# Batch-wise stage boundaries and dummy TensorE matmuls in an eight-stage transformer kernel

### What does this kernel compute?

```python
    x = x + _L0_xattn_ref(_layernorm(x), ctx, ...)   # linear attention, 16 heads
    x = x + _L0_ffn_ref(_layernorm(x), ...)          # ternary weights, relu squared
    x = x + _L1_xattn_ref(_layernorm(x), ctx, ctx, mask, ...)   # one head
    x = x + _L1_ffn_ref(_layernorm(x), ...)          # 8 experts, top 2
    x = x + _L2_xattn_ref(ctx, _layernorm(x), ctx, mask, ...)   # 16 heads of 8
    x = x + _L2_ffn_ref(_layernorm(x), ...)          # soft mixture, 16 experts, 64 slots
    x = x + _L3_xattn_ref(_layernorm(x), ctx, ctx, ...)         # 16 heads of 8
    x = x + _L3_ffn_ref(_layernorm(x), ...)          # nearest of 8 experts

    def _L1_ffn_ref(x, Wg, gamma, beta, W1, b1, W2, b2):
        scores = xf @ Wg
        w, idx = jax.lax.top_k(scores, K)
        w = jax.nn.softmax(w, axis=-1)
        xhat = (xf - mu) * jax.lax.rsqrt(var + EPS)
        normed = xhat[None, :, :] * gamma[:, None, :] + beta[:, None, :]
        h = jax.nn.relu(jnp.einsum('end,edf->enf', normed, W1) + b1[:, None, :])
        out = jnp.einsum('enf,efd->end', h, W2) + b2[:, None, :] + xf[None, :, :]
        cw = jnp.sum(w[..., None] * jax.nn.one_hot(idx, E, dtype=w.dtype), axis=1)
        y = jnp.einsum('ne,end->nd', cw, out)
```

### What does the change do?

At every boundary the norm now signals batch by batch, and TensorE transposes each batch as it comes (turned). In the expert stages MH is made before AN; in m2 AN is no longer made; in m1 the transposes of AN, their copy and the scores stand behind the first matmuls of expert 0. X is loaded first, and the context by ScalarE's queue. Dummy fp16 matmuls of 128x128 by 128x512, whose result nobody reads (warm), are put before the transposes of a2, a3, m2 and m3 (14 each), before the projection (2) and the selection (4) of an attention, before each pair of score banks in its loop (2 for each bank, 8 pairs in an attention) and before its tail (6).

```diff
...
-per("mn", mv=4, rs=2, xn=1, xh=1, xh_ps=1)
+per("mn", mv=4, rs=2, xh=NB, xh_ps=1)
+per("my", xn=NB)
...
             def rstd(v, fam, j=0):
 
-                pool.wait_ge(sem[f"{fam}_mv"], v(f"{fam}_mv", 3 * j + 3))
+                if fam == "mn":
+                    pool.wait_ge(sem["mn_mv"], v("mn_mv", 3))
+                    pool.tensor_tensor(MF[:, 1, :], MF[:, 0, :], EXPO[:, 0:NB], ALU.pow).then_inc(sem["mn_rs"], 1)
+                pool.wait_ge(sem[f"{fam}_mv"], v(f"{fam}_mv", 4 if fam == "mn" else 3 * j + 3))
                 pool.tensor_tensor(ARS[:, :], AVE[:, :], EXPO[:, 0:NB], ALU.pow).then_inc(sem[f"{fam}_rs"], 1)
-
-            def rstd_twice(v):
-
-                pool.wait_ge(sem["mn_mv"], v("mn_mv", 4))
-                pool.tensor_tensor(MF[:, 1, :], MF[:, 0, :], EXPO[:, 0:NB], ALU.pow).then_inc(sem["mn_rs"], 1)
...
             def m1():
                 v = turn("m1")
                 rstd(v, "mn")
-                rstd_twice(v)
 
                 pool.wait_ge(*ready("w1l", 1))
                 gain(1)
                 for s in range(M1N):
                     if s == 3:
-                        pool.wait_ge(sem["mn_xh"], v("mn_xh", 1))
+                        pool.wait_ge(sem["my_xn"], v("my_xn", NB))
...
+            act.dma_start(CT[:, :, :], t["ct"]).then_inc(loaded["ct"], 16)
...
                     if s == 4:
-                        act.wait_ge(sem["m1_xn_ps"], v("m1_xn_ps", 1))
-                        copy(ANT[:, :, :], bank4(0), "m1_xht")
...
+                        if (e, c) == (0, 1):
+                            act.wait_ge(sem["m1_xn_ps"], v("m1_xn_ps", 1))
+                            copy(ANT[:, :, :], bank4(0), "m1_xht")
...
                 dve.wait_ge(sem[f"{fam}_mv"], v(f"{fam}_mv", 3 * j + 2))
-                dve.tensor_scalar(AVE[:, :], AMV[:, :, 1], LN_EPS, None, ALU.add).then_inc(sem[f"{fam}_mv"], 1)
                 if fam == "mn":
 
                     dve.tensor_scalar(MF[:, 0, :], AMV[:, :, 1], 1.0 + eps, eps * LN_EPS, ALU.mult,
                                       ALU.add).then_inc(sem["mn_mv"], 1)
+                dve.tensor_scalar(AVE[:, :], AMV[:, :, 1], LN_EPS, None, ALU.add).then_inc(sem[f"{fam}_mv"], 1)
 
             def norm(v, fam, j, x):
 
-                dve.wait_ge(sem[f"{fam}_rs"], v(f"{fam}_rs", j + 1))
+                dve.wait_ge(sem[f"{fam}_rs"], v(f"{fam}_rs", 2 if fam == "mn" else j + 1))
                 for b in range(NB):
-                    last = dve.tensor_scalar(AN[:, b, :], x[:, b, :], AMV[:, b, 0:1], ARS[:, b:b + 1], ALU.subtract, ALU.mult)
-                last.then_inc(sem[f"{fam}_xn"], 1)
+                    dve.tensor_scalar(AN[:, b, :], x[:, b, :], AMV[:, b, 0:1], ARS[:, b:b + 1], ALU.subtract,
+                                      ALU.mult).then_inc(sem["my_xn" if fam == "mn" else f"{fam}_xn"], 1)
...
-            def head(s, v, x, eps, prev, k):
+            def head(s, v, x, eps, prev, k, alone=True):
 
                 if s == 0:
                     dve.wait_ge(sem[prev], k)
                     stats(v, "mn", 0, x, eps)
                 if s == 2:
-                    norm(v, "mn", 0, x)
-                    dve.wait_ge(sem["mn_rs"], v("mn_rs", 2))
+                    dve.wait_ge(sem["mn_rs"], v("mn_rs", 1))
                     for b in range(NB):
-                        last = dve.tensor_scalar(MH[:, b, :], x[:, b, :], AMV[:, b, 0:1], MF[:, 1, b:b + 1],
-                                                 ALU.subtract, ALU.mult)
-                    last.then_inc(sem["mn_xh"], 1)
+                        dve.tensor_scalar(MH[:, b, :], x[:, b, :], AMV[:, b, 0:1], MF[:, 1, b:b + 1], ALU.subtract,
+                                          ALU.mult).then_inc(sem["mn_xh"], 1)
+                    if alone:
+                        norm(v, "mn", 0, x)
...
+                    head(s, v, x, LN_EPS, "at_done", 1, alone=False)
...
+            def turned(k, src, name, first):
+
+                for b in range(NB):
+                    pe.wait_ge(sem[name], first + b)
+                    last = pe.transpose(bank(k, 128 * b, 128 * b + 128), src[:, b, :], IDN)
+                return last
+
+            def warm(k, n):
+
+                for _ in range(n):
+                    mm(bank(k), SELX[:, SEL_QH, 0, :], SELX[:, SEL_QH, :, :], start=True, stop=True)
...
-                after("xn", 1)
-                inc(flip(1, AN), "xn_ps")
+                inc(turned(1, AN, "a1_xn", 1), "xn_ps")
...
-                after("xn")
-                flip(0, AN).then_inc(sem["at_xn_ps"], 1)
+                warm(4, 14)
+                turned(0, AN, "at_xn", v("at_xn", 1)).then_inc(sem["at_xn_ps"], 1)
+                warm(3, 2)
                 after("xnt")
                 mm(bank(1), BDA[:, :] if stage == "a2" else late("q3"), ANT[:, :, :], start=True, stop=True).then_inc(sem["at_q_ps"], 1)
 
+                warm(5, 4)
                 after("ql")
...
                         if u >= 2:
                             after("exp", 2 * (u - 2) + 2)
+                        for dst in banks:
+                            warm(dst, 2)
...
                     outputs(u)
+                warm(2, 6)
                 after("on", 2 * NB)
                 flip(0, OB).then_inc(sem["at_ot_ps"], 1)
...
-                        pe.wait_ge(sem["mn_xn"], v("mn_xn", 1))
-                        flip(0, AN).then_inc(sem["m1_xn_ps"], 1)
-                        pe.wait_ge(sem["mn_xh"], v("mn_xh", 1))
-                        flip(1, MH).then_inc(sem["mn_xh_ps"], 1)
-                    if s == 5:
-                        after("xht", 1)
+                        turned(1, MH, "mn_xh", v("mn_xh", 1)).then_inc(sem["mn_xh_ps"], 1)
+                    if s == 11 + 1:
+                        turned(0, AN, "my_xn", v("my_xn", 1)).then_inc(sem["m1_xn_ps"], 1)
+                    if s == 11 + 3:
+                        after("xht", 2)
                         for b in range(NB):
                             last = mm(bank(2, E1 * b, E1 * b + E1), ANT[:, b, :], WGT, start=True, stop=True)
...
                     pe.wait_ge(sem["m2_" + name], v("m2_" + name, k))
                 for s in range(M2N):
                     if s == 0:
-                        pe.wait_ge(sem["mn_xh"], v("mn_xh", 1))
-                        flip(0, MH).then_inc(sem["mn_xh_ps"], 1)
+                        warm(5, 14)
+                        turned(0, MH, "mn_xh", v("mn_xh", 1)).then_inc(sem["mn_xh_ps"], 1)
...
                         pe.wait_ge(*ready("cents", 1))
                     if s == 3:
-                        pe.wait_ge(sem["mn_xh"], v("mn_xh", 1))
-                        flip(1, MH).then_inc(sem["mn_xh_ps"], 1)
+                        warm(5, 14)
+                        turned(1, MH, "mn_xh", v("mn_xh", 1)).then_inc(sem["mn_xh_ps"], 1)
...
-            load("ct", CT[:, :, :])
+            load("x", X[:, :, :])
             load("early", EAR[:, :])
-            load("x", X[:, :, :])
             load("rows", ROW[:, :])
...
```

More of the change, by code:

```diff
@@ L79, in per @@
         PER[f"{stage}_{name}"] = n
-per("a1", mv=9, rs=3, xn=3, xn_ps=3, xnt=3, xb=1, kv_ps=2, k=2, vv=1, kexp=1, kn=3, q_ps=1, q=3, exp=1, qk=3,
+per("a1", mv=9, rs=3, xn=3 * NB, xn_ps=3, xnt=3, xb=1, kv_ps=2, k=2, vv=1, kexp=1, kn=3, q_ps=1, q=3, exp=1, qk=3,
     kvs_ps=2, qt_ps=1, kvm=1, qt=1, num_ps=2, o=3, ot_ps=1, ot=1, proj_ps=1, x=2, h_ps=4, relu=4, sq=4, dn_ps=1,
     v1_ps=1, v1_sb=1, t_ps=1, t_sb=1, s_ps=1, nm=2, p=1, pt_ps=1, pt=1, pv_ps=1, done=1)
-per("at", mv=3, rs=1, xn=1, xn_ps=1, xnt=1, xb=1, q_ps=1, qh=1, ql=1, qx_ps=NK, qe=NK // 2, qf=NK // 2, s1_ps=NB * NJ, mx=NB * (NJ + 1),
+per("at", mv=3, rs=1, xn=NB, xn_ps=1, xnt=1, xb=1, q_ps=1, qh=1, ql=1, qx_ps=NK, qe=NK // 2, qf=NK // 2, s1_ps=NB * NJ, mx=NB * (NJ + 1),
     mxt_ps=NB, nh=NB, nm=NB, s2_ps=UNITS, exp=2 * UNITS, etl=UNITS - LAST, etd=LAST, pv_ps=UNITS, on=2 * NB, ot_ps=1, ot=1, proj_ps=1, done=1)
-per("mn", mv=4, rs=2, xn=1, xh=1, xh_ps=1)
+per("mn", mv=4, rs=2, xh=NB, xh_ps=1)
+per("my", xn=NB)
 per("m1", xx=1, xn_ps=1, xht=2, xlo=1, sc_ps=1, top=22, e2=1, cw_ps=1, cwt=1, cb_ps=E1, cbc=E1, ring=4 * E1,
@@ L94 @@
     silu=2 * E3, sg=2 * E3, hm=2 * E3, high=2 * E3, low=2 * E3, dn_ps=2 * E3, yt=1, y_ps=1, out=1, stored=1)
-RUN = dict(a2=dict(at=0), a3=dict(at=1), m1=dict(mn=0), m2=dict(mn=1), m3=dict(mn=2))
+RUN = dict(a2=dict(at=0), a3=dict(at=1), m1=dict(mn=0, my=0), m2=dict(mn=1), m3=dict(mn=2, my=1))
 CHUNK, PIECE = 2048, 512
@@ L414, in _ @@
             pool.wait_ge(loaded["rows"], 16)
-            pool.wait_ge(sem["a1_xn"], 1)
+            pool.wait_ge(sem["a1_xn"], NB)
             pool.tensor_tensor(X[:, :, :], X[:, :, :], BC[:, BP0, :].unsqueeze(1).to_broadcast([128, NB, D]),
@@ L478, in attention @@
                 rstd(v, "at")
-                pool.wait_ge(sem["at_xn"], v("at_xn", 1))
+                pool.wait_ge(sem["at_xn"], v("at_xn", NB))
```

(10 more changed lines are left out.)

### Where does the old version spend its time?

One profiled execution on the slowest core, in us unless ns is written; L12 is line 12 of the kernel. 1 busy time (PEld: TensorE's weight loads), 2 busy tenths in 40 slices (PEclk: granted clock), 3 DMA queues, 4 the chain that ended last, 5 costly groups with the idle time before them and its releaser, 6 DMA issues.

```text
span 403.1 us, 5466 instructions; the slowest of 8 cores (398.7 to 403.1 us)
## 1 busy us (share of the span) xinstructions
PE 306.8 (76%) x2015; PEld 190.3 (47%) x2015; DVE 212.2 (53%) x489; ACT 194.0 (48%) x400; POOL 127.1 (32%) x130
## 2 busy tenths in 40 slices
PE   3779996597999935679738877899936586379994
PEld 3558474453344412245533663688832365233441
DVE  1697744456467772433445872333332663448982
ACT  1320316338678831054604968788812584105552
POOL 2424641340000002045211763454510281304552
PEclk9955598659899985655555999999985555559997
DMA  8970000150355500000000000000000000000000
GB/s 241 311 259 2 0 0 2 52 156 1 108 206 208 208 0 2 0 2 3 2 1 0 0 2 0 2 2 0 3 0 0 2 3 0 0 2 0 2 1 26
DMA packets 3361, 18.22 MB, mean 45 GB/s; under 512 B 639, under 2 KB 895, under 8 KB 1799
## 3 DMA queue, kind: packets, MB, share of 16 engines
q1 hardware_dynamic: 3335, 17.87, 13.3%
HBM read 17.61 MB, written 0.26 MB: 44 GB/s over the span
## 4 chain that ended last, share of the span: by engine, by line
PE 47%; DVE 23%; ACT 12%; issue 6%; DMA 6%; POOL 5%; POOLq 0%; SPq 0%; ACTq 0%; DVEq 0%
PE PS L1312 5%; DVE MA L1077 5%; PE PS L1314 4%; PE PS L1313 4%; DMA AA<-in_split 4%; PE PS L1307 4%; DVE AN L866 2%; POOL ARS L394 2%; PE PS L1626 2%; ACT MA L768 2%; PE PS L1523 2%; PE PS L1516 2%; PE PS L1738 2%; POOL MA L458 2%; DMA X<-in_x 2%
## 5 line engine op out<-in xcount | busy, mean ns | idle before, releaser
L394 POOL TENSOR_TENSOR ARS<-AVE,EXPO 128x4 f32<-128x4 f32 x8 | 8.2, 1020 | 117.3 <-DVE AVE L856 91.4
L488 POOL TENSOR_TENSOR MA<-MA 120x1024 f16<-120x1024 f32 x12 | 25.5, 2126 | 48.0 <-ACT MA L678 47.9
L1626 PE MATMUL PS<-MA,W 128*128 128x512 f32 x64 | 33.2, 608 | 0.0
L1077 DVE TENSOR_REDUCE MA<-PS 128x4 f32<-128x480 f32 x32 | 19.5, 651 | 18.4 <-PE PS L1532 18.4
L539 POOL TENSOR_TENSOR MA<-MA 128x512 f16<-128x512 f32 x16 | 18.5, 1157 | 27.9 <-ACT MA L824 27.9
L699 ACT ACTIVATE MA<-PS,B1P 128x512 f32<-128x512 f32 x32 | 21.9, 684 | 10.0 <-PE PS L1626 5.8
L550 ACT ACTIVATE MA<-PS 128x512 f32<-128x512 f32 (+3 forms) x29 | 14.6, 503 | 23.8 <-PE PS L1504 15.8
L550 ACT ACTIVATE ANT<-PS 128x512 f32<-128x512 f32 x9 | 5.4, 595 | 36.7 <-PE PS L1307 36.6
L672 ACT ACTIVATE MA<-PS 120x1024 f32<-120x1024 f32 x16 | 16.4, 1024 | 13.4 <-PE PS L1544 13.1
L1307 PE MATMUL PS<-EAR,AN 128*128 128x128 f32 x36 | 9.4, 413 | 16.6 <-DVE AN L866 15.2
L1196 DVE SCALAR_TENSOR_TENSOR MA<-PS,BUS,MA 128x256 f32<-128x256 f32 x16 | 7.7, 484 | 18.4 <-ACT MA L745 18.4
(11 more groups left out here) (364 smaller groups left out, 942.8 us busy)
## 6 DMA issues: line engine op xcount, KB each, us to landing
AA<-in_split SPq DMA_DIRECT2D x9, 1024.0 KB, 5.9
W<-in_w SPq DMA_DIRECT2D x2, 2048.0 KB, 18.3
MA<-in_mid SPq DMA_DIRECT2D x1, 1216.0 KB, 9.6
SELX<-in_select SPq DMA_DIRECT2D x1, 512.0 KB, 16.4
ROW<-in_rows SPq DMA_DIRECT2D x1, 449.0 KB, 6.8
EAR<-in_early SPq DMA_DIRECT2D x1, 384.0 KB, 5.4
X<-in_x SPq DMA_DIRECT2D x1, 256.0 KB, 6.2
LAT<-in_late SPq DMA_DIRECT2D x1, 256.0 KB, 16.1
```

What stands on the lines that cost most here:

```text
L488: pool.tensor_tensor(ETL[u % 3][0:S2], ET[u % 2][0:S2], ETH[u % 3][0:S2], ALU.subtract).then_inc(sem["at_etl"], 1)
L1077: dve.tensor_reduce(MX[:, b, NK * j:NK * j + NK], bank(n % 2, 0, NK * S2).rearrange("p (h k) -> p h k", h=NK), AX.X, ALU.max, negate=True) ...
L1626: mm(bank((4, 0)[(e - 1) % 2]), W2[:, e - 1, c, :], HID[:, c, :], start=(c == 0), stop=(c == 3)).then_inc(sem["m1_dn_ps"], 1)
```

### What were the times without the change?

| | |
|---|---|
| time, median of 3 runs | 405.05 us (403.25 to 405.4) |
| profiled execution, its time | 404.93 us |
| its span on the slowest core | 403.1 us (cores 398.7 to 403.1) |
| PE busy | 306.8 us (76%) |
| DVE, ACT, POOL busy | 212.2, 194.0, 127.1 us |
| mean granted TensorE clock, per core | 0.752 to 0.778 |

### Faster or slower?

Run time went up by 0.58%.

The changed kernel takes 407.78 us (median of 20 runs), the kernel before 404.42 us: a ratio of 1.0058, interval 1.0035 to 1.0081. It is 0.6% slower, where 380 us was forecast.

The account below looks back on a forecast made before the run. Around the change a dependency chain, not one engine's throughput, was taken to bound the kernel. 405 minus 12 (boundaries, X) minus 14.5 (clock) gave 378.5, stated as 380 us, range 369 to 393.

Parts of the forecast that it names:

- Boundaries by batch and X first: Stage boundaries, expert heads, m1 and load order: 5 us from transposes, 3.3 from AN, 2 in m1, 1.5 from X; together 12.
- X first: Start of the kernel: loading X first in the queue saves 1.5 us.
- m1: Expert stage m1: one set of transposes, a 0.6 us copy and the scores leave the way, saving 2 us.
- the prediction had named it and allowed 1.5 us for it: In m1, converters and weight transfers absorb some head savings, so 378.5 us was stated as 380.
- Dummies in the heads: Stage heads at 2.4 GHz: 3 us saved per attention head, 2.7 for m2's logits, 2 in m3's head.
- the clock would survive the wait of 4.4 us: Attention head: fourteen dummies fill the 4.4 us wait with 0.02 busy, so 2.4 GHz was expected to survive.
- m2: Expert stage m2: the logits halve at 2.4 GHz, saving 2.7 us of 5.47.
- Tails: Attention tails: the output projection halves at 2.4 GHz, saving 1.4 us per tail.
- The loop of a2: Masks and scores at 2.4 GHz return 1.2 us per half-batch, dummies take 0.85: net 0.35 by eight, 3 us saved.
- The loop of a3: Without masks, the dummies cost more than they return: 2 us lost.
- The way to slower that was named: Both loops stay at 1.2 GHz; 16 half-batches carry 1.7 us of dummies, 27 against some 19 saved: 413 us.
- "slower": Whole kernel: the outcome that the change makes it slower, given a chance of 0.04.

### Why was the prediction wrong?

**The main cause.** The dummies in the loop of a3, the last attention, cost 13.0 us of the slowest core's time (394.75 us without them, 407.78 with them). This one term nearly cancels what the rest of the change gives. They stand in TensorE's queue behind its wait for VectorE's row maxima and ahead of the scores that VectorE waits for next. TensorE takes its queue in order here (dummies from 310.51 to 312.39 us, the scores from 312.39), so the eight dummies of each batch, in groups of 1.89 and 1.71 us, are links of the chain, and a batch takes 8.27 us instead of 4.74. On the three slowest cores that is 10 us in the loop and, with the dummies of the last batch, 3.6 in the tail. That their place matters, and not only their amount, is shown by a kernel with the same 144 dummies, the loops' ones issued ahead of that wait: 389.21 us. There the first batch with dummies took 6.04 us at the same 1.2 GHz, 2.2 us less. The amount is not free even so: that kernel's loop of a3 is 19.8 us, against 17.7 without dummies.

**Boundaries by batch and X first: right in kind, forecast 12 us, measured 5.8.** With no dummy at all the changed kernel took 398.91 us against 404.73. On the median core a2's head went from 15.1 to 13.7 us, m2 from 90.8 to 89.3, a3's head from 14.1 to 13.3, m3 from 58.8 to 56.9: 5.6 us in all. a1 went from 76.9 to between 74.5 and 75.9 us in the kernels with the new order of loads, but it took 75.8 us in a kernel with the old order too (the kernel before with loop dummies), so of the 1.5 us forecast for X first little is shown. The step that was mis-sized most is m1: 2 us forecast there, besides its shares of the transposes and of the norm AN, and the stage stayed at 70.1 to 70.7 us (70.7 before), although its expert matmuls started 6.1 instead of 8.0 us after the statistics. The chain through m1 has three transfers of later weights in it (6.11, 5.55 and 5.61 us after; 5.70, 5.92 and 5.72 before), and its end is set by them and by their conversion. That last point is read from the chain and not tested; the prediction had named it and allowed 1.5 us for it.

**Dummies in the heads: right in kind, forecast 10.7 us (13.5 with the two tails at 1.4 each), measured 8.15.** With dummies in the heads of the four stages only, the kernel took 390.76 us, against 398.91 with none. a2's head falls from 13.7 to 11.1 us, a3's from 13.3 to 10.7, m2 from 89.3 to 88.1, m3 from 56.9 to 55.4. The forecast was that the clock would survive the wait of 4.4 us before a2's transposes. It did not: it had been at 0.50 through all of that wait, and in the changed kernel it was 0.50 as the dummies began and 1.00 from 150 us on, in time for the projection (1.14 us instead of 2.09). The size was off in m2: the logits fell from 5.47 to 2.83 us where they were on the chain, and the stage gained 1.2, since more of ScalarE's exponentials came onto the chain behind them. In the changed kernel itself the heads gave less: a3's projection took 1.99 to 2.09 us on all eight cores, against 1.14 on six of eight with dummies in the heads only, and m2 gained nothing on the median core.

**Tails: the sign was wrong, forecast 2.8 us gained, measured 2.1 lost** (392.88 us with the tails' dummies, 390.76 without). The forecast was a halved output projection, at 2.4 GHz. The six dummies ran at 1.2 GHz, 2.58 us, partly on the chain, and the projection behind them stayed at 2.07 us.

**The loop of a2: forecast 3 us gained, measured none.** Taking its dummies out while a3's were already out moved the time from 394.75 to 392.88 us, within the intervals of both, and the loop took 27.9 us in either case on the median core. The prices were right: masks at 0.41 and 0.43 instead of 0.98 and 0.85 us, dummies at 0.86. At 2.4 GHz a batch took 7.61 instead of 8.17 us, 0.28 for each half where 0.35 was forecast. But in the first batch with dummies the first half ran at 1.2 GHz; that batch took 9.61 us, 1.4 more than before, and ate the gain of the others.

**The loop of a3: forecast 2 us lost, measured 13.0. This is the step that failed.** The sum took four dummies at 0.85 us for each half of a batch, the price at 2.4 GHz, and let faster scores pay most of it back. The clock did not hold: on the slowest core it was 1.00 as the loop began, TensorE was busy for 0.77 of 4 us in the first batch, and from 308 us to the end of the loop the clock was 0.50. The dummies took 1.71 to 1.89 us for each half, and no faster scores paid for them. The way to slower that was named had it right for this loop (1.7 us in each half at 1.2 GHz) and wrong for a2's; "slower" was given a chance of 4%. The page of the Trainium skill "TensorE: Matmul & The Clock Gate", section "Part 1: The HAM clock gate", has activity release the throttled clock; it also gives N divided by 1.2 GHz as the spacing of matmuls at the throttled clock, 427 ns at 512 columns. The trace agrees with the second: 1.71 us for four. As to the first, the clock did come back under the dummies of a2's head, but not in the loop of a3 on this core: the granted clock stood at 0.50 with TensorE busy for 9.34 of 10 us, 2048 dummy columns in each half included.

Added up, 404.4 - 5.8 - 8.15 + 2.1 + 1.9 + 13.0 = 407.5 us, with 407.8 measured. That is no test of the terms: each is the step from one kernel to the next in one order of taking parts out, and only the two measurements of the kernel before (404.42 and 404.73) do not cancel. In another order the terms could differ.

**What stays open.** Why the clock stays at 1.2 GHz through most of a3's loop, and not of a2's, was not tested. On all eight cores it was 1.00 as a3's loop began and 0.50 from 4 us later. Five of eight had it back for a part of that loop (0.77 to 0.88 in one stretch of 10 us) and three did not, in the same execution of the same program. With the dummies ahead of the wait all eight had it back.

### What carries over to other kernels?

A dummy matmul that is to raise the clock belongs before TensorE's wait, not after it: behind the wait it delays the very product that the other engine is waiting for, and it costs double when the clock has not risen (1.71 us for four, against 0.86). Price each group of dummies at 1.2 GHz first, and keep it only where the chain of waits has an idle stretch that long, or where the matmuls behind it are long enough to pay for it (here the heads, not the loop of a3 and not the tails; a2's loop gained 5.5 us once its dummies stood ahead of the wait). And when several parts are changed together, time each place by itself: here 14 us of gain lay hidden under 17 us of loss.

### What was not expected of the hardware?

A nearly busy TensorE did not get the fast clock in these traces: 0.50 granted at 9.34 of 10 us busy in a3's loop, while a2's loop with masks and the same dummies got 0.88 at 21.35 of 28 us busy, and in the kernel before it was 1.00 in m2 at 2.14 of 3. Here the busy share of the profile did not tell which clock was granted. The cores of one execution differed too: in the changed kernel the last attention's tail took 15.7 us on five cores and 18.5 on three, and since the slowest core is what counts, the span went from 399.1 (median core) to 405.2 us; before the change that gap was 1.6 us.
